# Down in three column blocks per token group and a shared fourth, with tiles used as quantised and copy loads on ScalarE's queue

## The edit

- Down has 112 steps in place of 128. Blocks 0 to 2 run for the first group (48 steps), then for the second (48 steps, copies); block 3 runs last, 16 steps, each tile used for both groups at once in eight PSUM banks. In its last six steps (106 to 111) the order is turned: one token chunk of one group takes its matmuls of all six tiles, then the next chunk.
- Sixteen Down tiles at most are quantised ahead and stored, every third one of the 48; the other new tiles are used straight from the ring when quantised, and those of block 3 are never stored.
- Copy loads, those of gate and up too, are issued by ScalarE, one step after the ring slot's former user; SyncE issues weight loads alone, and at the end the loads of x1 and the stores of y, which GpSimd issued before.
- Quantising runs one step further ahead; the time tables of the two late transforms carry overdrafts from step to step; wfb buffers 5 and 6 stay in use longer.
- Statistics, deviation, final sum and store are done per token chunk as it ends.

```diff
-NSTEP = NGU + 128
+DN1, DNJ, LAST = NGU + 48, NGU + 96, NGU + 106
+NSTEP = NGU + 112
...
-    JOB, COPY = 3.35, 0.84
+    JOB, COPY, EARLY = 3.35, 0.84, 16
...
-        slots = (0, 1, 2) if s < 10 or s >= FIRST_C - 2 else (0, 1, 2, 3, 4, 5, 6)
+        slots = (0, 1, 2) if s < 10 or s >= FIRST_C + 24 else (0, 1, 2, 5, 6)
+        if 10 <= s < FIRST_C - 2:
+            slots = (0, 1, 2, 3, 4, 5, 6)
...
-        while n < len(grps) and s >= NS - 2:
+        while n < len(grps) and s >= NS + 2:
...
-            elif sd and not sums_left["d"] and s > sd + 3 and dma + JOB + COPY <= pe:
-                add(("d", nd), None, slots)
+            elif nd < EARLY and sd and not sums_left["d"] and s > sd + 3 and dma + JOB + COPY <= pe:
+                add(("d", 3 * nd), None, slots)
+                ents[-1].at = s
                 nd += 1
                 dma += JOB + COPY
             else:
                 break
             n += 1
-    for s in range(128):
-        slots = (0, 1, 2, 7)
-        if s >= nd and s < 64:
-            nd = s + 1
-            dma += JOB
-        at_step.append(add(("d", s % 64), NGU + s, slots))
-        dma = max(dma, pe - 8.0) + COPY
-        pe += 3.9
-        if nd < 64 and dma + JOB + COPY <= pe:
-            add(("d", nd), None, slots)
-            nd += 1
-            dma += JOB + COPY
+    for s in range(112):
+        at_step.append(add(("d", s % 48 if s < 96 else s - 48), NGU + s, (0, 1, 2, 7)))
...
-    return ENT_AT[min(step + 2, NSTEP - 1)].i + 1
+    return ENT_AT[min(step + (3 if step >= 10 else 2), NSTEP - 1)].i + 1
...
+def copies_after(step):
+
+    return [e for e in ENTS if e.of is not None and ENTS[e.i - RING].at + 1 == step]
...
-        t, ip, ia, im = t_had, 0, 0, 1
+        t, ip, ia, im, vb, ab = t_had, 0, 0, 1, 0.0, 0.0
         while im < na:
-            vb, ab = vfree(t), afree(t)
+            vb, ab = vfree(t) + min(vb, 0.0), afree(t) + min(ab, 0.0)
...
-    Transform(2, 16, 2, T8, lambda t: 5.3 if t < T8 + 16 else 2.2, lambda t: 2.0,
+    Transform(2, 16, 2, T8, lambda t: 5.3 if t < T8 + 16 else 2.4, lambda t: 2.0,
               (48, 8, 8, 6, 4, 8)),
-    Transform(3, 16, 2, T9, lambda t: 5.3 if t < T9 + 16 else 3.4, lambda t: 2.5,
+    Transform(3, 16, 2, T9, lambda t: 5.8 if t < T9 + 16 else 3.1, lambda t: 2.3,
...
-    x1_t = [[late[g * 4 + c].bitcast(BF16) for c in range(CPG)] for g in range(2)]
-    out_t = [[late[8 + 2 * c + h].bitcast(F32) for h in range(2)] for c in range(CPG)]
+    x1_t = [[wfb[c // 2][:].bitcast(BF16)[:, c % 2 * D:(c % 2 + 1) * D] for c in range(CPG)],
+            [late[c].bitcast(BF16) for c in range(CPG)]]
+    out_t = [[wfb[(2, 7)[c % 2]][:, h * 1024:(h + 1) * 1024] for h in range(2)] for c in range(CPG)]
+    out_t += [[late[4 + 2 * c + h].bitcast(F32) for h in range(2)] for c in range(CPG)]
...
+                t.wait_ge(s_gue, k - 3) if k >= 4 else t.wait_ge(s_we, 29 + k)
...
+        def down_part(step, g, tok, bank):
+            k4 = (step - NGU) % 16
+            w = tq[ENT_AT[step].slot][:].rearrange("p j c -> p (j c)")
+            for kk in range(4):
+                mm = t.matmul(out=ps[bank][:, 0:512],
+                              lhsT=XQ_DST[2 + g][k4][:, kk * 512 + tok * 128:
+                                                     kk * 512 + tok * 128 + 128],
+                              rhs=w[:, kk * 512:(kk + 1) * 512], start=(k4 == 0 and kk == 0),
+                              stop=(k4 == 15 and kk == 3))
+            return mm
+
         def down(step):
-            e = ENT_AT[step]
-            d = step - NGU
-            g, cb, k4 = d // 64, d // 16 % 4, d % 16
-            wait_tile(e)
-            if cb == 0:
-                t.wait_ge(s_xq, 8 + 16 * g + k4 + 1)
-            w = tq[e.slot][:].rearrange("p j c -> p (j c)")
-            for tok in range(CPG):
-                if k4 == 0:
-                    if d == 0:
-                        t.wait_ge(s_gue, NUNIT)
-                    else:
-                        t.wait_ge(s_dev, (d // 16 - 1) * 4 + tok + 1)
-                for kk in range(4):
-                    mm = t.matmul(out=ps[tok][:, 0:512],
-                                  lhsT=XQ_DST[2 + g][k4][:, kk * 512 + tok * 128:
-                                                         kk * 512 + tok * 128 + 128],
-                                  rhs=w[:, kk * 512:(kk + 1) * 512], start=(k4 == 0 and kk == 0),
-                                  stop=(k4 == 15 and kk == 3))
-                if k4 == 15:
-                    mm.then_inc(s_dnb, 1)
+            b, k4 = (step - NGU) // 16, (step - NGU) % 16
+            wait_tile(ENT_AT[step])
+            if b in (0, 3):
+                t.wait_ge(s_xq, 8 + 16 * (b // 3) + k4 + 1)
+            for g in range(2) if b == 6 else (b // 3,):
+                for tok in range(CPG):
+                    if k4 == 0 and b == 0:
+                        t.wait_ge(s_gue, NUNIT - 3 + tok)
+                    elif k4 == 0 and b != 3:
+                        t.wait_ge(s_dev, 4 * (0, 0, 1, 2, 2, 3, 4 + g)[b] + tok + 1)
+                    mm = down_part(step, g, tok, tok + 4 * (b in (3, 5) or g and b == 6))
+                    if k4 == 15:
+                        mm.then_inc(s_dnb, 1)
             if k4 < 15:
                 mm.then_inc(s_dn, 1)
+
+        def down_last():
+            for g in range(2):
+                for tok in range(CPG):
+                    for step in range(LAST, NSTEP):
+                        if g == 0 and tok == 0:
+                            wait_tile(ENT_AT[step])
+                        mm = down_part(step, g, tok, 4 * g + tok)
+                    mm.then_inc(s_dnb, 1)
...
-        for step in range(NSTEP):
+        for step in range(LAST):
             beside(step)
             for n in (1, 2):
                 if step == STEP_SUM[n] + 1:
                     weight_sums(n)
             gate_up(step) if step < NGU else down(step)
+        down_last()
...
+        bsty, mvy, rstdy = (bst, bstw), (mv, mvw), (rstd, rstdw)
+
+        def final_stats(g, cb, toks):
+            for c in toks:
+                v.wait_ge(s_dev, (24 if cb == 3 else g * 12 + 4 * cb) + (4 * g if cb == 3 else 0) + c + 1)
+                own(v.bn_stats(out=bsty[g][:, c, 6 * cb:6 * cb + 6],
                                in_=y_t[g][c][:, cb * 512:(cb + 1) * 512]))
-            if cb == 3:
-                own.wait()
-                for c in range(CPG):
-                    own(v.bn_aggr(out=mv[:, c, :], in_=bst[:, c, :]), s_fv if c == CPG - 1 else None)
+                if cb == 3:
+                    own.wait()
+                    own(v.bn_aggr(out=mvy[g][:, c, :], in_=bsty[g][:, c, :]), s_fv)
 
         def final_sum(g, c):
-            v.wait_ge(s_fr, g + 1)
-            tok = own(v.tensor_scalar(out=y_t[g][c], in0=y_t[g][c], scalar1=mv[:, c, 0:1],
-                                      scalar2=rstd[:, c:c + 1], op0=OP.subtract, op1=OP.mult))
-            v.wait_ge(s_x1l, 16 * 2 * CPG)
-            if g:
-                v.wait_ge(s_yst, 16 * 2 * CPG)
+            v.wait_ge(s_fr, 4 * g + c + 1)
+            tok = own(v.tensor_scalar(out=y_t[g][c], in0=y_t[g][c], scalar1=mvy[g][:, c, 0:1],
+                                      scalar2=rstdy[g][:, c:c + 1], op0=OP.subtract, op1=OP.mult))
+            v.wait_ge(s_x1l[4 * g + c], 16)
+            if g == 0 and c >= 2:
+                v.wait_ge(s_yst[c - 2], 32)
             own.need(tok)
             for h in range(2):
-                own(v.tensor_tensor(out=out_t[c][h], in0=y_t[g][c][:, h * 1024:(h + 1) * 1024],
+                own(v.tensor_tensor(out=out_t[4 * g + c][h], in0=y_t[g][c][:, h * 1024:(h + 1) * 1024],
                                     in1=x1_t[g][c][:, h * 1024:(h + 1) * 1024], op=OP.add), s_fo)
...
-                for slot in range(3, 7):
-                    wait_job(v, [j for j in JOBS if j.slot == slot][-1])
+            if step >= FIRST_C and kind == "g" and oc % 8 == 0:
+                wait_job(v, [j for j in JOBS if j.slot == 3 + oc // 8][-1])
...
-            d = step - NGU - 16
+            d = step - NGU - 17
             if d >= 0 and d % 16 == 0:
-                final_stats(d // 64, d // 16 % 4)
-            if d - 48 in (6, 8, 10, 12):
-                final_sum(0, (d - 48 - 6) // 2)
-        final_stats(1, 3)
-        for c in range(CPG):
-            final_sum(1, c)
+                final_stats(d // 48, d // 16 % 3, range(CPG))
+        for g in range(NG):
+            for c in range(CPG):
+                final_stats(g, 3, (c,))
+                final_sum(g, c)
...
-        def inv_std(sem):
-            own(s.activation(out=rstd[:], in_=mv[:, :, 1], func=AF.Ln, bias=EPS))
+        def final_rstd(g, c):
+            s.wait_ge(s_fv, 4 * g + c + 1)
+            r, m = (rstd, rstdw)[g][:, c:c + 1], (mv, mvw)[g][:, c, 1:2]
+            own(s.activation(out=r, in_=m, func=AF.Ln, bias=EPS))
             own.wait()
```

(124 more changed lines are left out.)

## The computation

```python
def h_bitlinear(x, w):
    xq = act_quant(fwht(x))        # per-token absmax, 8 bit
    wq = weight_quant(w)           # mean |w| as scale, ternary
    return jnp.einsum('bsh,oh->bso', xq, wq)
gate = h_bitlinear(hidden_states, w_gate)      # 2048 -> 8192
up = h_bitlinear(hidden_states, w_up)          # 2048 -> 8192
return h_bitlinear(jax.nn.silu(gate) * up, w_down)   # 8192 -> 2048
...
x = x + _layernorm(attn(_layernorm(x)))
x = x + _layernorm(ffn(_layernorm(x)))
```

## Where the time went without the edit

| | us |
|---|---|
| median of 3 runs | 2568.5 (2566.55 to 2570.74) |
| profiled execution, its own time | 2564.78 |
| its span, slowest of 8 cores (2543.7 to 2563.3) | 2563.3 |
| PE (TensorE matmul) busy | 2200.0 (86%) |
| DVE (VectorE) busy | 1195.2 (47%) |
| ACT (ScalarE) busy | 1270.3 (50%) |
| mean DMA traffic | 220 GB/s |

### One profiled run, no edit

The page is one execution under the profiler, slowest core; times in us unless marked ns, Lnnn a source line. Parts: engine busy times, 40 slices in busy tenths (PEclk is TensorE's granted clock), DMA queues, the critical chain, the costliest instruction groups (busy, mean ns, idle before and its releaser), DMA issues.

```text
span 2563.3 us, 31007 instructions; the slowest of 8 cores (2543.7 to 2563.3 us)
## 1 busy us (share of the span) xinstructions
PE 2200.0 (86%) x10489; PEld 1020.5 (40%) x10648; DVE 1195.2 (47%) x1676; ACT 1270.3 (50%) x1332; POOL 100.4 (4%) x188
## 2 busy tenths in 40 slices
PE   3875999999798677889999999889987987859996
PEld 2433445554343333334444444334433433324442
DVE  4543043555557465345444444257675677412002
ACT  3623474434344656878665554456666548610000
POOL 0000000000000001000000000000000000001000
PEclk9987999999999899999999999999998998989998
DMA  7745598878750587999999997547666456746222
GB/s 217 263 157 218 172 216 238 226 193 220 162 142 33 181 288 247 337 339 341 328 325 311 315 316 262 188 144 276 227 228 222 152 206 235 261 160 222 74 78 91
DMA packets 106621, 564.66 MB, mean 220 GB/s; under 512 B 12576, under 2 KB 13216, under 8 KB 52194
## 3 DMA queue, kind: packets, MB, share of 16 engines
q1 hardware_dynamic: 86546, 478.33, 54.6%
q0 software_dynamic: 19920, 84.33, 13.1%
HBM read 550.45 MB, written 46.14 MB: 233 GB/s over the span
## 4 chain that ended last, share of the span: by engine, by line
PE 59%; DMA 11%; DVE 10%; ACT 9%; issue 9%; DVEq 0%; ACTq 0%; SPq 0%; another core or an unknown queue 0%; POOL 0%; POOLq 0%
PE ps L977 25%; PE ps L996 11%; PE ps L925 5%; DMA wfb<-wut 4%; PE ps L757 4%; ACT wfb L1735 3%; PE ps L778 3%; PE ps L862 3%; PE ps L725 2%; DMA wfb<-wdt 2%; ACT P L1770 2%; DMA tern_d<-tq 1%; PE ps L700 1%; DMA xin<-x_own 1%; PE ps L656 1%
## 5 line engine op out<-in xcount | busy, mean ns | idle before, releaser
L977 PE MATMUL ps<-xq,tq 128*128 128x512 bf16 x4009 | 910.4, 386 | 53.9 <-DVE tq L1309 25.4
L977 PEld LDWEIGHTS ps<-xq,tq 128*128 128x128 fp8e4 x4096 | 404.6, 99 | 556.8 <-issue 97.0
L1735 ACT ACTIVATE wfb<-wfb,is_col 128x2048 int8<-128x2048 f32 x192 | 382.2, 1994 | 190.2 <-DMA wfb<-wdt 97.8
L996 PE MATMUL ps<-tq,P 128*128 128x512 fp8e4 x1664 | 383.4, 391 | 81.2 <-DMA tq<-tern_d 53.9
L1538 ACT ACTIVATE wfb<-wfb 128x2048 f32<-128x2048 f32 x175 | 333.3, 1905 | 154.9 <-DMA wfb<-wut 63.6
L1309 DVE TENSOR_SCALAR tq<-wfb 128x2048 fp8e4<-128x2048 int8 x192 | 234.7, 1223 | 267.5 <-ACT wfb L1735 251.9
L996 PEld LDWEIGHTS ps<-tq,P 128*128 128x128 bf16 x1664 | 165.5, 100 | 294.4 <-issue 112.8
L1498 DVE SCALAR_TENSOR_TENSOR P<-ps,s,P 128x512 f16<-128x512 f32 x128 | 96.0, 750 | 249.0 <-PE ps L977 248.6
L1817 ACT ACTIVATE sig_scr<-P 128x512 f16<-128x512 f16 x128 | 78.2, 624 | 198.8 <-DVE P L1491 198.7
L925 PE MATMUL ps<-P,hi_t 128*128 128x512 f16 x640 | 148.1, 380 | 27.4 <-ACT P L1763 22.8
L1826 ACT ACTIVATE P<-ps,deq 128x512 f16<-128x512 f32 x24 | 16.2, 684 | 216.8 <-PE ps L996 216.8
(11 more groups left out here) (191 smaller groups left out, 1958.0 us busy)
## 6 DMA issues: line engine op xcount, KB each, us to landing
wfb<-wgt SPq DMA_DIRECT2D x128, 1024.0 KB, 9.2
wfb<-wut SPq DMA_DIRECT2D x128, 1024.0 KB, 9.6
wfb<-wdt SPq DMA_DIRECT2D x128, 1024.0 KB, 7.0
tq<-tern_d SPq DMA_DIRECT2D x128, 256.0 KB, 3.1
tern_gu<-tq POOLq DMA_DIRECT2D x64, 256.0 KB, 7.0
tq<-tern_gu SPq DMA_DIRECT2D x64, 256.0 KB, 4.2
tern_d<-tq POOLq DMA_DIRECT2D x64, 256.0 KB, 4.4
xin<-x_pre SPq DMA_DIRECT2D x8, 1024.0 KB, 10.2
```

The source lines that it names most:

```text
L977: mm = t.matmul(out=ps[k % 4][:, 0:512], lhsT=tq[e.slot][:, j, :], rhs=xq[g][:, j, :], start=(j == 0), stop=(j == 15))
L996: mm = t.matmul(out=ps[tok][:, 0:512], lhsT=XQ_DST[2 + g][k4][:, kk * 512 + tok * 128: kk * 512 + tok * 128 + 128], rhs=w[:, kk * 512:(kk ...
L1735: s.activation(out=w.bitcast(I8T)[:, 0:D], in_=w, func=AF.Copy, scale=is_col[:, m:m + 1]).then_inc(s_wsc, 1)
```

## A guess before measuring

The prediction took TensorE to bound the kernel in Down where its tiles are ready in time. From 2568.5 us it took 70 for Down and 12 for the tail, giving 2486.5, likeliest 2485, range 2462 to 2522 us.

## Timing with the edit

The kernel now needs 3.6% less time.

| | before | after |
|---|---|---|
| median, us | 2569.62 (4 runs; lowest 2566.55) | 2476.58 (4 runs; lowest 2474.06) |
| ratio | | 0.9635, 95% interval 0.9619 to 0.9651 |
| profiled execution, us | 2564.78 | 2474.06 |
| span, slowest core | 2563.3 | 2472.5 |
| PE busy | 2200.0 (86%) | 2197.2 (89%) |

The kernel is 93 us faster. TensorE is busy about as long as before; what went is mostly idle time. (The two busy totals can't be compared closely, since the trace before lacks 159 of its 10,648 matmul records; Down's 2048 are complete in both.) Some executions of any of these kernels run in a slower state, which the medians include and the ratios leave out. The kernel before was also 4 to 7 us slower beside the experiments than here, so small differences between kernels are better judged by the ratios. Down's matmul is now L986, gate and up's L978, the Hadamard quad's L927.

The account below looks back on a forecast made before the run.

Parts of the forecast that it names:

- The size of the loss in Down: Down, first group's pass: about 86 us lost against the second group's pace, about 70 of them expected back.
- the queue and the reloads: Down: most new tiles skip store and reload, remaining reloads no longer block weight loads; about 70 us back.
- The mechanism named for it: Down: TensorE waits 57.9 us for reloaded ternary tiles, because copy loads share one queue with weight loads, behind a store.
- The tail: After the last matmuls: only the last token remains; other tokens' sums and three quarters of the statistics leave, about 12 us.
- The rival: Gate and up: ScalarE, blocked on TensorE's steps, delays scaling and sigmoids beyond Down's gain; about 2590 us, chance of slower 0.05.

## Afterwards

### Why the time fell, and where the prediction held

The kernel became 93 us faster (ratio 0.9635); 2485 us were forecast and 2476.6 measured. By the two traces, Down's matmul stage shrank from 594.5 to 511.8 us (82.7 us), the tail after the last matmul from 25.9 to 9.4 us (16.5 us), and gate and up grew by 3.7 us. The main cause is that TensorE no longer starves in Down's first pass: its waits between Down's first matmul and 2350 us fell from 75.5 us (57.9 for reloaded tiles, 13.5 for an evacuation, 1.8, 1.6 and 0.7) to 9.3 (4.1 + 2.8 + 1.5 + 0.7 + 0.2), and its matmuls, no longer slowed by a lower granted clock after idle time, took 452.9 in place of 469.2 us. Of the parts of the change that were undone one at a time, the one that counts most for this is the time table, which spreads the second group's transform over more steps: with the old one put back alone the kernel took 2510.3 us, and Down 31 us more.

- **The size of the loss in Down held.** The prediction took the second group's pass as the floor and found 86 us lost in the first; 82.7 came back (78.3 by the medians of the eight cores). It allowed for only 70, because the second group's transform, it said, must now end within 48 steps in place of 64. That is not what the change does: by the code the transform ended at step 42 of Down before, and ends at step 52 now, beside the second group's first steps. It was given more room and not less, and TensorE's waits at its Hadamard quads are 2.2 us (1.5 + 0.7). That the forecast of 2485 us came so near owes something to luck: the two parts that it named, the queue and the reloads, gave 43.7 of the 78.3 us when they were added first (21.7 + 22.0).
- **The mechanism named for it was a part of the cause, and a smaller one.** The prediction laid the wait for reloaded tiles to one queue that issues copies and weight loads in order, behind stores. Moving the copies to ScalarE alone in the old kernel gave 19 to 22 us in Down and 0.66% in all, and TensorE still waited 49.2 us for reloads. In the new kernel with all tiles reloaded, the queue makes the same 19 to 20 us of Down (539.1 against 519.2). But with most tiles used straight from the ring, putting the copies back into SyncE's queue cost 7.7 us in Down, 5.4 of them a wait for the last gate and up results, and the whole kernel was no slower (2470.4 us), with 330.4 us of that queue spent waiting. A queue full of waits was no bottleneck there: TensorE waited for none of its copies in Down. Whether copies in a queue that holds up neither weight loads nor ScalarE would have freed more in the old kernel was not tried.
- **What freed TensorE was several things, none enough alone.** In the order in which they were added to the old kernel, Down went, by the medians of the eight cores, from 590.4 to 568.7 (queue), 546.7 (tiles used as quantised), 529.1 (time table), 512.1 us (block order, one more step of lead and smaller things): four parts of about the same size, 17 to 22 us. Undone alone in the new kernel, the transforms' old time table costs 32.0 us in Down and 31 to 34 in all, the reload of all tiles 7.2 and 7 to 12 (not clear of the noise), the queue 6.7 and nothing; reload and queue together 26.4 and 12 to 14. The largest of the parts that were undone alone is thus the time table (in the old kernel, added third, it gave 17.6 us), to which the prediction gave no term: it spreads the second group's transform after the Hadamard quads over 35 steps in place of 25, so that VectorE's clamps and ScalarE's scalings find room beside it. With the old table TensorE waited 18.8 us for clamped tiles and 10.1 us for an evacuation, though weight loads were ahead (SyncE's queue waited 243.5 us for VectorE to give buffers back). How much of the last 17 us is the block order and how much the further lead stays open; neither was undone in the new kernel.
- **The tail held, a little undersized.** 12 us were forecast for finishing one token chunk at a time, 16.5 came. The sums of the other chunks leave the tail as counted. The rest lies after the last sum: from its end to the end of the span it was 9.0 us with the stores issued by GpSimd (2554.31 to 2563.3) and is 4.3 us with SyncE (2468.23 to 2472.5); this is read from the two traces and was not tried by itself. The turned order of the last six steps is what makes it work: with chunks finished singly but the steps in order, the tail was 39.6 us, 30 us worse, since all eight chunks then ended together and their sums stood in a row, 5 us each; in the new kernel they stand in the same row, but seven of them beside matmuls.
- **The rival was real but small.** ScalarE, blocked on TensorE's steps, does delay gate and up, and by the same amount wherever it was tried: from their first to their last matmul (medians of the eight cores) they took 1098.5 us in the old kernel and 1112.4 with the copies moved there alone, 1113.3 in the new kernel and 1098.9 with the copies moved back. TensorE's wait for reloaded gate and up tiles was 17.1 us in the new kernel against 1.1. That is 14 us, not the 105 of the forecast's slower case, and in the new kernel it is more than the move gives in Down. The Trainium skill, Trainium Kernel Development and Optimization, Key Constraints, states that transfers issued from SyncE, ScalarE and GpSimd share the same 16 DMA engines, so that a second issuing engine saves only issue time. The new kernel's times agree, where moving the copies gained nothing (2476.6 against 2470.4 us); the old kernel's do not quite, where the move made Down 19 to 22 us shorter, most likely because weight loads no longer stood behind the waits for stores in the queue's program order.

### What to carry to other kernels

When the profile names a late reload, ask also which compute engines stand before the tile: a stall that one wait is blamed for may be held by several limits of like height, and removing one moves the wait to the next name. Work that shares in-order engines with the critical tiles should be spread over as many steps as its own deadline allows. In the last block, let the independent outputs end one by one, each at least as far apart as its epilogue takes (here 24 matmuls, 5.2 us at 3.45 us for 16, against 4.95 us of epilogue, so there is little room left), and do not put transfers on an engine whose program is locked to the matmuls without checking the stages where it was not the limit.

### What the runs showed that was not expected

- SyncE's queue spent 330.4 of some 390 us waiting for TensorE to free slots, with no wait of TensorE for its copies, while in the kernel before 231.5 us of waits for stores (1850 to 2350 us) stood beside 57.9 us of stall. The waiting time of a queue does not by itself tell its cost.
- Idle time is paid twice: beside 66 us less of waits in Down (75.5 to 9.3, without the wait before its first matmul), its matmuls were 16.3 us shorter, at a granted clock of 0.97 to 1.00 from 2100 to 2200 us where it had been 0.86 to 0.93.
- Token chunks that end together cost about 5 us each in a row at the end (sums at 2469.44, 2474.38, 2479.62 and 2484.56 us), mostly VectorE's own instructions: of 4.95 us about 4.2 are its statistics and sums and 0.42 ScalarE's two steps for the deviation, which VectorE waits for before it goes on.
